# An adjacency product with residual and row normalisation: eight groups instead of six share the first four parts of x, all eight banks hold sums, epilogues start nine tiles apart

### Which function is being tuned?

```python
def _L0_gnn_ref(input, A, W):
    hidden = input * W
    return A @ hidden
x = _layernorm(x + _L0_gnn_ref(x, adj, L0_gnn_W), axis=-1)   # x: 8192 x 128, adj: 8192 x 8192, f32
```

### What does the change do?

Tiles 0 to 31 now interleave eight groups over parts 0 to 3. Tiles 32 to 103 interleave groups 0 to 5 over parts 4 to 15. Tiles 104 to 127 finish groups 6 and 7, and from tile 128 group follows group. All eight banks are used for sums; the tile that TensorE turns into (`turned`) is now bank 2 of the sums. Epilogues start at least nine tiles apart, not ten; the offsets of their steps from that start are unchanged. A part of x is loaded and split two tiles ahead of its first use, as before, which for parts 1 to 4 means every eight tiles. The semaphore that counts copied banks no longer has a first count from elsewhere. TensorE's loop covers groups 9 to 14, where it covered 6 to 14.

```diff
-BANKS = 7
+BANKS = 8
 FIRST = 6
+WIDE = 4
-APART = 10
+APART = 9
+LOOP = 9
...
+def first_of(k):
+    return k * BANKS if k <= WIDE else WIDE * BANKS + (k - WIDE) * FIRST
...
 def tile_at(t, tpg):
-    if t < FIRST * tpg:
-        return t % FIRST, t // FIRST
+    if t < first_of(WIDE):
+        return t % BANKS, t // BANKS
+    if t < first_of(tpg):
+        t -= first_of(WIDE)
+        return t % FIRST, WIDE + t // FIRST
+    if t < BANKS * tpg:
+        t -= first_of(tpg)
+        return FIRST + t // (tpg - WIDE), WIDE + t % (tpg - WIDE)
     return t // tpg, t % tpg
...
     def last_tile(g):
-        return FIRST * (TPG - 1) + g if g < FIRST else (g + 1) * TPG - 1
+        return max(t for t in range(TILES) if tile_at(t, TPG)[0] == g)
...
+    TURN_BANK = (GROUPS + 2) % BANKS
...
-        turned = ctx.enter_context(nc.psum_tensor("turned", [P, BLOCKS * F], F32))
+        turned = sums[:, TURN_BANK]
...
-                elif (t + 2) % FIRST == 0 and t + 2 < FIRST * TPG:
-                    load_x((t + 2) // FIRST)
+                elif t + 2 in new_x:
+                    load_x(new_x.index(t + 2))
...
-                act.wait_ge(banks_left, g + 2)
+                act.wait_ge(sums_copied, g + 1)
...
-            def group(g, after):
-                pe.wait_ge(banks_left, g - BANKS + 2)
+            def group(g, like):
+                pe.wait_ge(sums_copied, g - BANKS + 1)
...
-            for t in range(PACED, FIRST * TPG):
+            for t in range(PACED, BANKS * TPG):
                 g, k = tile_at(t, TPG)
                 products(t, g, k, g, t % HI, t % LO, k == TPG - 1)
-            with pe.Fori(FIRST, GROUPS - 1, LAP) as g:
+            for g in range(BANKS, LOOP):
+                group(g, g)
+            with pe.Fori(LOOP, GROUPS - 1, LAP) as g:
                 for after in range(LAP):
-                    group(g + after, after)
-            pe.wait_ge(banks_left, GROUPS - 1 - BANKS + 2)
+                    group(g + after, LOOP + after)
+            pe.wait_ge(sums_copied, GROUPS + 3 - BANKS)
```

More of the change, by code:

```diff
@@ L95, in resnorm_program @@
     assert FINE <= FIRST and QUARTERS % RAW == 0 and HALVED % RAW == 0 and FIRST < BANKS
+    new_x = [first_of(k) for k in range(TPG)]
     PACED = QUARTERS + HALVED
     assert LAG < CHUNKS
-    assert (GROUPS - 1 - FIRST) % LAP == 0 and LAP * TPG % HI == 0 and LAP * TPG % LO == 0
-    assert FIRST * TPG % HI == 0 and FIRST * TPG % LO == 0 and ON_PE <= 2 and FIRST >= BANKS - 1
+    assert (GROUPS - 1 - LOOP) % LAP == 0 and LAP * TPG % HI == 0 and LAP * TPG % LO == 0
+    assert LOOP * TPG % HI == 0 and LOOP * TPG % LO == 0 and ON_PE <= 2 and LOOP >= BANKS
+    assert PACED <= first_of(TPG)
     def last_tile(g):
-        return FIRST * (TPG - 1) + g if g < FIRST else (g + 1) * TPG - 1
+        return max(t for t in range(TILES) if tile_at(t, TPG)[0] == g)
     def epilogue_from(g):
@@ L236, in resnorm_program @@
         planes_turned = sem("planes_turned")
-        banks_left = sem("banks_left")
+        sums_copied = sem("sums_copied")
         z_joined = sem("z_joined")
@@ L387, in copy_sums @@
                 act.activation(yT[:, :], sums[:, g % BANKS], ACT.Copy, scale=w_sb[:, 0:1])\
-                   .then_inc(banks_left, 1)
+                   .then_inc(sums_copied, 1)
             def split_planes(g):
-                act.wait_ge(banks_left, g + 2)
+                act.wait_ge(sums_copied, g + 1)
                 if g:
@@ L431, in _ @@
             act.dma_start(raw[:, 0, 0], head[0, 0]).then_inc(quarter_loaded[0][0], 16)
-            act.activation(root[0:1, 0:1], nc.const_aps.tensor(1.0, (1, 1), F32), ACT.Sqrt)\
-               .then_inc(banks_left, 1)
+            act.activation(root[0:1, 0:1], nc.const_aps.tensor(1.0, (1, 1), F32), ACT.Sqrt)
             act.wait_ge(eps_made, 1)
@@ L440, in _ @@
                 split_tile(t)
-                if (t + 2) % FIRST == 0 and t + 2 < FIRST * TPG:
-                    split_x((t + 2) // FIRST)
+                if t + 2 in new_x:
+                    split_x(new_x.index(t + 2))
                 for done in epilogue_of(t, COPY_AFTER):
@@ L608, in high_chunk @@
                 g, k = tile_at(t, TPG)
-                if t % FIRST == 0 and c < 2:
+                if g == 0 and c < 2:
                     pe.wait_ge(x_hi_made, c + 1 if t == 0 else k + 2)
@@ L671, in products @@
                 mm.then_inc(tile_used, 1)
-            def group(g, after):
-                pe.wait_ge(banks_left, g - BANKS + 2)
+            def group(g, like):
+                pe.wait_ge(sums_copied, g - BANKS + 1)
                 for k in range(TPG):
-                    s = after * TPG + k
+                    s = like * TPG + k
                     products(g * TPG + k, g, k, g % BANKS, s % HI, s % LO, k == TPG - 1)
```

### Where does the old version spend its time?

The page is one execution under the profiler, slowest core; times in us unless marked ns, Lnnn a source line. Parts: engine busy times, 40 slices in busy tenths (PEclk is TensorE's granted clock), DMA queues, the critical chain, the costliest instruction groups (busy, mean ns, idle before and its releaser), DMA issues.

```text
span 711.3 us, 8779 instructions
## 1 busy us (share of the span) xinstructions
PE 703.9 (99%) x3126; PEld 581.3 (82%) x3126; DVE 636.4 (89%) x564; ACT 580.5 (82%) x540; POOL 37.1 (5%) x20
## 2 busy tenths in 40 slices
PE   8999999999999999999999999999999999999997
PEld 6788888888888888888888888888888888888886
DVE  6898998899888888898998989999999999989997
ACT  7898998777777767779889889789788788797783
POOL 0111111111222100000000000000000000000000
PEclk9999999999999999999999999999999999999999
DMA  9999999999999999999999999999999999999980
GB/s 330 405 407 418 418 419 418 421 427 427 426 425 426 427 416 352 426 360 387 418 357 428 397 383 432 400 393 429 394 385 427 406 406 428 417 401 421 427 319 30
DMA packets 69393, 281.51 MB, mean 396 GB/s; under 512 B 20976, under 2 KB 21744, under 8 KB 42736
## 3 DMA queue, kind: packets, MB, share of 16 engines
q1 hardware_dynamic: 69072, 280.78, 98.8%
q10 hardware_dynamic: 288, 0.33, 0.1%
HBM read 273.22 MB, written 4.19 MB: 390 GB/s over the span
## 4 chain that ended last, share of the span: by engine, by line
PE 97%; DMA 1%; SPq 1%; DVE 1%; ACT 1%; issue 0%; ACTq 0%; DVEq 0%
PE sums L661 26%; PE sums L664 26%; PE sums L669 26%; PE sums L613 6%; PE sums L628 6%; PE sums L620 6%; DMA raw<-head_l 1%; SPq L307 1%; ACT a_hi L376 0%; PE sums L696 0%; PE sums L690 0%; PE sums L687 0%; DVE a_lo L479 0%; PE turned L711 0%; DVE stats L510 0%
## 5 line engine op out<-in xcount | busy, mean ns | idle before, releaser
L479 DVE TENSOR_TENSOR a_lo<-raw,a_hi 128x2048 fp32r<-128x2048 f32 (+2 forms) x310 | 591.5, 1937 | 66.1 <-ACT a_hi L376 63.8
L376 ACT ACTIVATE a_hi<-raw 128x2048 fp32r<-128x2048 f32 (+1 forms) x398 | 506.7, 1295 | 116.0 <-PE sums L664 66.7
L661 PE MATMUL sums<-a_hi,x_hi 128*128 128x512 f32 x820 | 219.2, 389 | 0.0
L669 PE MATMUL sums<-a_lo,x_hi 128*128 128x512 f32 x820 | 219.2, 389 | 0.0
L664 PE MATMUL sums<-a_hi,x_lo 128*128 128x512 f32 x820 | 219.2, 389 | 0.0
L669 PEld LDWEIGHTS sums<-a_lo,x_hi 128*128 128x128 f32 x820 | 153.9, 188 | 32.1
L664 PEld LDWEIGHTS sums<-a_hi,x_lo 128*128 128x128 f32 x820 | 153.9, 188 | 32.0
L661 PEld LDWEIGHTS sums<-a_hi,x_hi 128*128 128x128 f32 x820 | 153.8, 188 | 31.9
L613 PE MATMUL sums<-a_hi,x_hi 128*128 128x512 f32 x192 | 75.5, 393 | 0.7 <-ACT a_hi L376 0.5
L620 PE MATMUL sums<-a_hi,x_lo 128*128 128x512 f32 x192 | 74.6, 390 | 0.0
L628 PE MATMUL sums<-a_lo,x_hi 128*128 128x512 f32 x192 | 74.4, 390 | 0.2 <-DVE a_lo L479 0.2
(11 more groups left out here) (53 smaller groups left out, 81.9 us busy)
## 6 DMA issues: line engine op xcount, KB each, us to landing
raw<-adj_l SPq DMA_DIRECT2D x208, 1024.0 KB, 9.0
raw<-adj_l SPq DMA_DIRECT2D x60, 512.0 KB, 12.2
raw<-head_l SPq DMA_DIRECT2D x71, 256.0 KB, 9.1
x_sb<-x_l SPq DMA_DIRECT2D x15, 256.0 KB, 11.2
out_l<-o_sb SPq DMA_DIRECT2D x15, 256.0 KB, 9.0
x_sb<-xT_l SPq DMA_DIRECT2D x2, 256.0 KB, 9.7
raw<-head_l ACTq DMA_DIRECT2D x1, 256.0 KB, 3.3
turned_planes<-planes SPq DMA_TRANSPOSE x14, 5.7
```

Source lines behind the costliest of these rows:

```text
L376: act.activation(hi_of(t, cs), raw[:, t % RAW, cs], ACT.Copy).then_inc(hi_made, 1)
L479: vec.tensor_tensor(lo_of(t, cs), raw[:, t % RAW, cs], hi_of(t, cs).bitcast(F32), ALU.subtract).then_inc(lo_made, 1)
L661: pe.matmul(sums[:, bank], x_hi[:, k, c * F:(c + 1) * F], a_hi[:, hi, c], start=(k == 0 and c == 0), stop=False)
L669: mm = pe.matmul(sums[:, bank], x_hi[:, k, c * F:(c + 1) * F], a_lo[:, lo, c], start=False, stop=(end and c == CHUNKS - 1))
```

### What were the times without the change?

| | before |
|---|---|
| median of 3 runs | 713.28 us (712.95 to 713.7) |
| the profiled execution: its own time | 713.05 us |
| the profiled execution: span | 711.3 us |
| TensorE matmul busy | 703.9 us (99%), 3126 instructions |
| VectorE busy | 636.4 us (89%) |
| ScalarE busy | 580.5 us (82%) |
| GpSimd busy | 37.1 us (5%) |
| granted TensorE clock, mean | 1.00 of full |
| HBM read over the span | 273.22 MB |

### What did the forecast say?

The prediction took TensorE to bound the kernel where the change acts. From 713.3 us it took 0.1 us of gain and added 0 us for the later loads, giving 713.2 us, with a range of 712.4 to 714.8 us.

### Did it help?

Run time went up by 1.4%.

| | before | after |
|---|---|---|
| median | 713.28 us (5 runs, 712.95 to 713.7) | 722.07 us (5 runs, 721.89 to 724.38) |
| ratio after/before, 95% interval | | 1.0135 (1.0124 to 1.0146) |
| the profiled execution: its own time | 713.05 us | 724.38 us |
| the profiled execution: span | 711.3 us | 722.6 us |

The kernel is 8.8 us slower. (The ratio is estimated over all the runs; the two medians alone stand at 1.0123 to each other.) The profiled execution after is the slowest of its five, so its trace shows 11.3 us more than the one of before.

A forecast was written before the change was run, and what follows sets the result against it.

The forecast's parts named there:

- TensorE bounds the kernel, and eight groups bring nothing: Where the change acts, TensorE is busy nearly throughout; thinner loads and splits of x gain 0 to 0.2 us.
- The wait for the join grows by one tile, from 3.9 to some 6.6 us: On SyncE's queue ahead of the DMA transpose: nine tiles apart, each such wait grows by about 2.7 us.
- So I expect the later loads to be absorbed: 0 us: Loads queued behind SyncE's wait come later but cost 0 us; a miss would recur some 11 times.
- in flight: Loads land in 9.6 us, so three to four tiles are under way during SyncE's wait.
- the catch-up: After the wait, ScalarE needs 1.92 us and VectorE 2.29 us of a tile's 2.7 us, so both catch up.
- the lead of two tiles, 5 us: With three buffers of halves, ScalarE and VectorE run about two tiles, 5 us, ahead of TensorE.
- The case on the other side: Held loads cost VectorE its lead; TensorE waits 0.4 us in 11 epilogues: 717.7 us; 15% for slower by over 0.2%.

### Why was the prediction wrong?

The main cause: the kernel became 8.8 us slower because SyncE, which issues both the loads of adj and the DMA transposes, stood 7.4 us instead of 3.9 us in each wait for the previous group's join, and the loads queued behind came too late. (The join is ScalarE's step that reads the turned sums; the next transpose writes over them. A hold is the time from the end of the last load's issue ahead of a transpose to the end of the transpose's own issue, in which no load goes out: 5.2 us before and 8.8 us after, medians.) With the transpose's place moved by one tile of loads, and nothing else, the changed kernel took 713.34 us; with the nine-tile spacing alone the kernel before took 721.88 us; with the wait for the join removed by a second buffer the changed kernel took 715.36 us.

- **TensorE bounds the kernel, and eight groups bring nothing: right.** The forecast booked a gain of 0 to 0.2 us. From 40 to 360 us the changed kernel did 178 or 179 matmuls in 40 us, as before. With the transpose issued one tile of loads later, the whole rest of the change is in and the ratio to the kernel before is 1.0005 (0.9995 to 1.0014), so that order of tiles, eighth bank and shared turn show no measurable price or gain.
- **The wait for the join grows by one tile, from 3.9 to some 6.6 us: right in kind, 0.8 us short.** Measured were 88.9 us in 12 waits, 7.4 us each; the first of them took the 6.6 us. On this the Trainium skill has a rule (DMA: Bandwidth & Descriptors, Anatomy of one DMA — SWDGE (gpsimd) path): DMA engines don't wait on semaphores, the wait happens on the issuing sequencer before dispatch. The trace agrees: between 397.90 and 405.41 us nothing was issued, although VectorE had freed buffers at 400.63 and 403.13 us.
- **"So I expect the later loads to be absorbed: 0 us": the step that failed.** The delayed loads were to cost nothing; in the profiled execution they cost TensorE 11.1 us. The step rested on three numbers, and none was of how early a load lands before its use. First, in flight: three to four tiles were taken to cover the hold. They kept the DMA engines fed up to the transpose (448 GB/s from 402.0 to 405.4 us), but a load issued late lands late all the same: ScalarE idled 2.77 us, up to 413.48 us, for the first held load, where it had waited 0.3 us in all from 280 to 640 us before. Second, the catch-up was worked out from the splits alone, ScalarE's 1.92 us and VectorE's 2.29 us of the 2.7 us of a tile. That leaves out the epilogue's own work: with it VectorE was busy 257.0 of 280 us in the kernel before, which leaves some 0.2 us a tile and not 0.4 us (an estimate: 23.0 us over 103 tiles). And the loads have to catch up too. In the windows behind a hold of the changed kernel they moved at most 434 GB/s; 1.05 MB at that rate is 2.4 us, an estimate, which gains only 0.3 us a tile on TensorE, and while the transpose ran it was 283 GB/s. Whether the loads or VectorE are the slower link in catching up, no run isolates. Third, the lead of two tiles, 5 us, was an argument from the three buffers. It took the first two long holds (the transposes at 328 and 353 us), for up to 360 us no matmul was late; then 49 matmuls, the 11.1 us, were lost up to 640 us. A delay that recurs every nine tiles must be paid back within nine tiles; a lead pays once.
- **The case on the other side: right in kind, short in size.** It named held loads and a lost lead of VectorE, at 0.4 us in each of 11 epilogues and 717.7 us. Measured are 8.8 us over 12 transposes, 0.7 us each. It lay within the 15% given to a slower kernel, when the trace of the kernel before had shown SyncE's waits but had not been asked how long before its use each load landed. That was the number to get: in the kernel before, how much ScalarE's start on a tile lay behind the landing of its load, just behind a transpose.

What stays open: the changed kernel with the second buffer is 2.0 us slower than before (0.16 to 0.37%) with a median hold of only 5.7 us, though five of thirteen are 6.2 to 8.0 us. The transposes there take 4.9 or 6.2 us to issue and 11.2 us from issue to landing; which of this costs the rest was not isolated. Nor was it measured how much of a hold ten tiles pay back and nine do not: at ten apart a hold of 7.7 us cost 3.7 us, at nine apart no run had that hold.

### What carries over to other kernels?

A queue that issues in order couples all that it carries. When a step of an epilogue sits on the loads' queue, its place must be chosen against the event that it waits for, and a change of the spacing moves the two against each other: here 9 instead of 10 turned a free wait into 8.8 us, and one more tile of distance took it back. Ask of a periodic delay what is paid back in one period, by the slowest link of the chain with the epilogue's own work counted in, and not how large the lead is. And count matmuls in windows: the busy share showed 99% in both kernels.

### What did the runs show of the hardware that was not expected?

- The same DMA transpose of 0.26 MB landed after 4.2 us from SyncE's queue when that had been idle for 7 us (the changed kernel), after 11.2 us (median) when loads were still under way ahead of it (the changed kernel with a second buffer for turned sums), and after 21.6 us from ScalarE's queue beside the loads, where the kernel took 837 to 854 us. The Trainium skill says (DMA: Bandwidth & Descriptors, Queues, rings and completion order) that each engine takes turns between its queues, a whole packet at a time. In the last case packets of both queues do stand side by side, but not in equal numbers: 63 of the transpose's beside 337 of the loads' from 354 to 360 us, 763 beside 193 from 360 to 366 us. And from 366 to 372 us all queues together moved only 89 GB/s, while loads issued beside the transpose took 18 us to land; what held them, no run shows.
- Issuing a transpose kept SyncE's queue for 1.24 us in most turns of the changed kernel, but for up to 7.1 us when it came right behind loads that were still under way. Taking away the wait for the join thus moved part of the hold into the issue.
